# A Mamba cross block and a ternary FFN: the FFN row tile in fixed places over two scan periods, and three buffers for weight chunks

**Profile.** The page is one execution under the profiler, slowest core; times in us unless marked ns, Lnnn a source line. Parts: engine busy times, 40 slices in busy tenths (PEclk is TensorE's granted clock), DMA queues, the critical chain, the costliest instruction groups (busy, mean ns, idle before and its releaser), DMA issues.

```text
span 936.7 us, 7751 instructions
## 1 busy us (share of the span) xinstructions
PE 629.2 (67%) x2258; PEld 234.7 (25%) x2258; DVE 715.1 (76%) x873; ACT 522.4 (56%) x750; POOL 470.2 (50%) x229
## 2 busy tenths in 40 slices
PE   6436647586678686858685867767676756656775
PEld 3101113333233132313131312222222212222332
DVE  2389786898786979797888788788989798854552
ACT  3577735645557556464747474646564656344552
POOL 1054534344274748473747466474757475643422
PEclk9756767777677797878788787868686869787897
DMA  3699613427420102043101111233111110000000
GB/s 86 137 341 275 218 29 119 129 67 230 143 90 23 35 10 53 6 131 74 45 24 35 33 35 34 62 98 79 34 34 34 35 34 23 1 11 11 13 12 22
DMA packets 38553, 68.06 MB, mean 73 GB/s; under 512 B 10816, under 2 KB 13376, under 8 KB 36336
## 3 DMA queue, kind: packets, MB, share of 16 engines
q1 hardware_dynamic: 38512, 67.57, 25.2%
HBM read 46.32 MB, written 4.46 MB: 54 GB/s over the span
## 4 chain that ended last, share of the span: by engine, by line
PE 35%; DVE 30%; ACT 12%; issue 11%; DMA 9%; SPq 2%; POOL 0%; POOLq 0%; ACTq 0%; DVEq 0%
DVE hb L910 12%; DVE dbu_ps L901 8%; PE ring L1304 8%; PE y_ps L1284 8%; PE ring L1359 7%; PE du_ps L1273 6%; DMA x<-in_L_ffn_w_dram 4%; DMA dl_rep<-delta 3%; ACT dA L676 3%; PE ring L1222 2%; DMA h<-in_L_ffn_w_dram 2%; PE y_ps L1295 2%; DVE u L856 2%; SPq L393 1%; PE ring L1348 1%
## 5 line engine op out<-in xcount | busy, mean ns | idle before, releaser
L540 POOL TENSOR_TENSOR hb<-hb,c_rep 128x2048 f32<-128x2048 f32 x64 | 289.6, 4525 | 315.3 <-DVE hb L910 306.8
L910 DVE TENSOR_TENSOR_SCAN hb<-dA,dbu_ps 128x1024 f32<-128x1024 f32 x128 | 291.8, 2280 | 8.8 <-ACT dA L676 3.7
L1273 PE MATMUL du_ps<-du,sel_q 32*128 32x512 f32 x128 | 103.0, 895 | 220.5 <-DVE dbu_ps L901 220.4
L676 ACT ACTIVATE dA<-dl_rep,a_neg 128x511 f32<-128x511 f32 x256 | 161.9, 709 | 15.4 <-DMA dl_rep<-delta 12.3
L901 DVE TENSOR_TENSOR dbu_ps<-du_ps,b_rep 128x1024 f32<-128x1024 f32 x128 | 157.0, 1226 | 6.1 <-PE du_ps L1273 3.9
L1284 PE MATMUL y_ps<-hb,sel_s 128*32 128x512 f32 x512 | 142.7, 709 | 0.0
L1273 PEld LDWEIGHTS du_ps<-du,sel_q 32*128 32x128 f32 x128 | 25.1, 243 | 260.5 <-issue 251.9
L525 POOL TENSOR_TENSOR h<-h,g3b 128x1024 f32<-128x1024 f32 x24 | 55.9, 2352 | 66.2 <-ACT work L740 66.2
L687 ACT ACTIVATE h<-ring,deq 128x512 f32<-128x512 f32 x48 | 33.0, 687 | 100.1 <-PE ring L1304 100.1
L1359 PE MATMUL ring<-w3T,hT 128*128 128x512 fp8e4 x256 | 75.6, 462 | 5.8 <-issue 4.6
L1304 PE MATMUL ring<-w2T,a12T 128*128 128x512 fp8e4 x256 | 71.0, 403 | 10.9 <-DVE h L925 10.9
(11 more groups left out here) (140 smaller groups left out, 916.4 us busy)
## 6 DMA issues: line engine op xcount, KB each, us to landing
dl_rep<-delta SPq DMA_DIRECT2D x256, 64.0 KB, 2.0
h<-in_L_ffn_w_dram SPq DMA_DIRECT2D x12, 1024.0 KB, 5.5
x<-in_L_ffn_w_dram SPq DMA_DIRECT2D x12, 1024.0 KB, 6.2
xt<-in_x_dram SPq DMA_DIRECT2D x16, 256.0 KB, 3.5
b_rep<-bc_scratch SPq DMA_DIRECT2D x16, 256.0 KB, 4.5
c_rep<-bc_scratch SPq DMA_DIRECT2D x16, 256.0 KB, 5.6
x<-in_x_dram SPq DMA_DIRECT2D x4, 1024.0 KB, 7.4
out_dram<-x SPq DMA_DIRECT2D x16, 256.0 KB, 2.3
```

Source lines behind the costliest of these rows:

```text
L540: g.tensor_tensor(hb[:, s % 4, :, :], hb[:, s % 4, :, :], c_rep[:, :, :], ALU.mult)\
L676: ins = a.activation(dA[:, s % 2, i, 1:L], dl_rep[:, s % 2, 1:L], ACT.Exp, scale=a_neg[:, s % 16, i:i + 1])
L910: v.tensor_tensor_scan(hb[:, s % 4, 2 * half:2 * half + 2, :].rearrange("p a l -> p (a l)"), dA[:, s % 2, 2 * half:2 * half + 2, :].rearra ...
L1273: mm(du_ps[:, :], sel_q[rows, :], du[rows, k % 2, :], start=True, stop=True).then_inc(du_bc, 1)
```

**Starting point.**

- median of 3 runs (lowest to highest): 931.42 us (929.79 to 937.34)
- the profiled execution: 939.2 us, span 936.7 us
- busy: VectorE (DVE): 715.1 us (76%)
- busy: TensorE (PE): 629.2 us (67%)
- busy: ScalarE (ACT): 522.4 us (56%)
- busy: GpSimd (POOL): 470.2 us (50%)
- first and last scan on VectorE start at: 46.7 and 814.0 us
- a period in the middle (from one update of x1 by the scan's output, at 504.10 us, to the next, at 554.53 us): 50.4 us
- wait of the residual addition (line 1019) for the down product behind the last scan: 18.2 us, 4 times, of 49.1 us in the whole span
- chain that ended last, by engine: PE 35%, DVE 30%, ACT 12%, issue 11%, DMA 9%

**Task.**

```python
# x: (4, 512, 512), ctx: (4, 512, 256); DI = 512 channels, DS = 16 states
x = x + tanh(g_xattn) * ssm(ctx, layernorm(x), ...)
x = x + tanh(g_ffn) * ffn(layernorm(x), ...)

def ssm(hidden, z, ...):
    u = silu(causal_conv4(in_proj_w @ hidden^T) + conv_b)
    dt_lo, Bm, Cm = split(x_proj_w @ u)
    delta = softplus(dt_proj_w @ dt_lo + dt_proj_b)
    A = -exp(A_log)
    state = state * exp(delta * A) + (delta * u) * Bm      # over 512 steps, 16 states for each channel
    y = sum_n(state * Cm) + D * u
    return y * silu(z)

def ffn(x, ...):                                           # 2048 rows, H = 2048
    return linear_bit(silu(linear_bit(x, w1, g1)) * linear_bit(x, w2, g2), w3, g3)

def linear_bit(x, w, g):
    xq = round to 8 bits, one scale for each row, of g * rmsnorm(x)
    wq = round(tanh(w / mean|w|)) * arctanh(mean|w|)       # ternary weights
    return xq @ wq^T
```

**Change tried.**

- The row tile's stages (normalise, gains, quantise, transpose, gate and up products, hidden scales, quantise, transpose, down product, output) get new places. Gate and up products of all four column chunks come in quarter 3 of the tile's first period, instead of half there and half in quarter 0 of the next. The up product (`mul_up`) of chunks 0 and 1 is done on VectorE at the end of quarter 3, that of 2 and 3 in quarter 0. The down product moves from quarter 3 to quarter 2, its addition from quarter 0 to quarter 3.
- The input projection, the convolution's taps, the silu of z and u and the softplus move too: `in_proj` from quarter 2 to quarter 0, the silus from the start of quarter 0 to the end of quarter 3.
- `sum_states(2k)` moves from quarter 2 to quarter 3, behind two of the four gate and up products; the skip term becomes a step of its own in quarter 1.
- Weight chunks have three buffers (`h` and two of `x1`) instead of two; the absolute sums are spread 0, 2, 2, 3, 3, 2 over the first six steps instead of two each; some first loads come later.
- In the tail, rows get buffers and scales of their own (in the free `dA` and `b_rep`), normalise runs two tiles ahead, hidden quantise and gate silu are interleaved, the last product with C and the gains of tile 12 are done on VectorE.

The diff, cut to its core:

```diff
+WB = 3
...
 def abs_chunks(s):
 
-    return [2 * s, 2 * s + 1] if s < WCH // 2 else []
+    first = (0, 0, 2, 4, 7, 10, WCH)
+    return range(first[s], first[s + 1]) if s + 1 < len(first) else []
...
-            return x1[:, 2, :, :] if j % 2 else h[:, :].rearrange("p (t d) -> p t d", t=4)
+            return x1[:, j % WB, :, :] if j % WB else h[:, :].rearrange("p (t d) -> p t d", t=4)
...
+        def rows_of(ft):
+
+            if ft <= TAIL:
+                return a12[:, :, :]
+            j = ft - TAIL - 1
+            return dA[:, j // 2, 2 * (j % 2):2 * (j % 2) + 2, :]
+
+        def rows_T(ft):
+
+            if ft <= TAIL:
+                return a12T[:, :, :, :]
+            return b_rep[:, 0, ft - TAIL - 1, :].bitcast(BF16).rearrange("p (m a b) -> p m a b", m=2, a=ET)
 
...
                     s = Q * k + q
                     if s >= 1:
                         times_c(s - 1)
+                    if q == 0 and gt >= 0:
+                        h_gain(gt, 0)
+                        h_gain(gt, 1)
                     if q == 1:
+                        if gt >= 0:
+                            hidden_rstd(gt)
+                        if k + 1 < KQ:
+                            mul_du(k + 1)
                         z_rstd(k)
-                        if gt >= 0:
-                            h_gain(gt, 0)
-                            h_gain(gt, 1)
-                            hidden_rstd(gt)
                         if f >= 0:
                             row_rstd(f)
-                    if q == 2:
-                        if k + 1 < KQ:
-                            mul_du(k + 1)
-                        if f >= 0:
                             mul_gains(f)
-            times_c(Q * KQ - 1)
             h_gain(TAIL - 1, 0)
+            row_rstd(TAIL)
             h_gain(TAIL - 1, 1)
             hidden_rstd(TAIL - 1)
-            row_rstd(TAIL)
-            mul_gains(TAIL)
-            row_rstd(TAIL + 1)
+            for ft in range(TAIL + 1, NT):
+                row_rstd(ft)
+            mul_gains(TAIL + 1)
             for ft in range(TAIL, NT):
-                if ft + 1 < NT:
-                    mul_gains(ft + 1)
+                if ft + 2 < NT:
+                    mul_gains(ft + 2)
                 h_gain(ft, 0)
                 h_gain(ft, 1)
                 hidden_rstd(ft)
-                if ft + 2 < NT:
-                    row_rstd(ft + 2)
...
-                    if q == 0:
+                    if q == 2:
+                        if f >= 0:
+                            normalise(f)
                         if g >= 0:
-                            for c in range(4):
-                                gate_silu(g, c)
-                        if k >= 1:
-                            silu_z(k - 1)
-                        if k == 1:
-                            silu_u(ET)
-                        if k >= 1 and k + ET < KQ:
-                            silu_u(k + ET)
-                        if k >= 1:
-                            a.preload_act_table_set(EXP_LN)
+                            evac_hT(g)
+                    if q == 3 and f >= 0:
+                        evac_aT(f)
                     if s + 1 < Q * KQ:
                         exps(s + 1)
-                    if q == 1:
-                        if et == ET - 1 and b + 1 < B:
-                            xproj_evac(b + 1)
+                    if q == 0:
+                        if k + AHEAD < KQ:
+                            tap(k + AHEAD)
                         if g >= 0:
                             square_sum(g, 0)
                             square_sum(g, 1)
+                        if et == ET - 1 and b + 1 < B:
+                            xproj_evac(b + 1)
+                    if q == 1:
                         if k + 1 < KQ:
                             softplus(k + 1)
-                    if q == 2:
-                        if k + AHEAD < KQ:
-                            tap(k + AHEAD)
-                        if f >= 0:
-                            normalise(f)
                         if g >= 0:
                             quant_hidden(g)
-                    if q == 3:
-                        if et == 2 and b + 2 < B:
-                            ctx_evac(b + 2)
-                        if g >= 0:
-                            evac_hT(g)
-                        if f >= 0:
-                            quant(f)
+                    if q == 2 and f >= 0:
+                        quant(f)
+                    if q == 3 and et == 2 and b + 2 < B:
+                        ctx_evac(b + 2)
                     if TERN_AT < s <= TERN_AT + WCH:
 
                         c = s - TERN_AT - 1
@@ -795,8 +804,17 @@
                             filled(act, ("wT", c, i))
                             a.activation(wT_dst(c, i), wT_src(c, i), ACT.Sign, bias=minus_magic[:, :], saturate=False)\
                              .then_inc(wT_done, 1)
-                    if q == 3 and f >= 0:
-                        evac_aT(f)
+                    if q == 3:
+                        if f >= 0:
+                            for c in range(4):
+                                gate_silu(f, c)
+                        silu_z(k)
+                        if k == 0:
+                            silu_u(ET)
+                        if k + AHEAD < KQ:
+                            silu_u(k + AHEAD)
+                        if k + 1 < KQ:
+                            a.preload_act_table_set(EXP_LN)
                     for c in abs_chunks(s):
                         act.wait_ge(*chunk_ld(c))
                         a.activation(chunk_buf(c), chunk_buf(c), ACT.Abs, accum_out=wsum[:, c:c + 1])\
@@ -804,29 +822,35 @@
                     if s == TERN_AT - 1:
                         act.wait_ge(w_scale, 1)
                         a.activation(at[:, 6, :], at[:, 5, :], ACT.Ln).then_inc(at_ln, 1)
-            for c in range(4):
-                gate_silu(TAIL - 1, c)
-            silu_z(KQ - 1)
-            square_sum(TAIL - 1, 0)
-            square_sum(TAIL - 1, 1)
+            last = TAIL - 1
+            square_sum(last, 0)
+            square_sum(last, 1)
             normalise(TAIL)
-            quant_hidden(TAIL - 1)
-            evac_hT(TAIL - 1)
+            quant_hidden(last)
             quant(TAIL)
+            evac_hT(last)
+            normalise(TAIL + 1)
             evac_aT(TAIL)
             for ft in range(TAIL, NT):
-                if ft + 1 < NT:
-                    normalise(ft + 1)
-                for c in range(4):
-                    gate_silu(ft, c)
-                if ft > TAIL:
-                    quant_hidden(ft - 1)
+                more, late = ft + 1 < NT, ft > TAIL
+                gate_silu(ft, 0)
+                if ft + 2 < NT:
+                    normalise(ft + 2)
+                gate_silu(ft, 1)
+                if more:
+                    quant(ft + 1)
+                if late:
+                    quant_hidden(ft - 1, [0])
+                gate_silu(ft, 2)
+                if late:
+                    quant_hidden(ft - 1, [1])
+                gate_silu(ft, 3)
+                if late:
                     evac_hT(ft - 1)
+                if more:
+                    evac_aT(ft + 1)
                 square_sum(ft, 0)
                 square_sum(ft, 1)
-                if ft + 1 < NT:
-                    quant(ft + 1)
-                    evac_aT(ft + 1)
             quant_hidden(NT - 1)
...
+            def last_times_c():
+
+                s = Q * KQ - 1
+                dve.wait_ge(scan_done, 2 * (s + 1))
+                dve.wait_ge(ld_c, 64 * B)
+                v.tensor_tensor(hb[:, s % 4, :, :], hb[:, s % 4, :, :], c_rep[:, :, :], ALU.mult).then_inc(hc_last, 1)
...
                     add_input(s, 0)
-                    if q == 0 and o >= 0:
-                        output(o)
-                    if q == 1 and k >= 1:
-                        gated_y(k - 1)
-                    if q == 2 and g >= 0:
-                        max0 = hidden_max(g, 0)
-                    if q == 3 and f >= 0:
-                        quant_scales(f)
+                    if q == 0 and g >= 0:
+                        mul_up(g, 2)
+                    if q == 1 and g >= 0:
+                        hidden_max(g, 0)
+                    if q == 2:
+                        if f >= 0:
+                            row_bias(f)
+                        if g >= 0:
+                            evac_hT(g)
+                    if q == 3 and g >= 0:
+                        output(g)
                     scan(s, 0)
-                    if q == 0:
-                        dve.wait_ge(ld_xt[k % 2], 16 * (k // 2 + 1))
-                        st = mark(v.bn_stats(zst[:, :], xt[:, k % 2, :]))
-                    if q == 2 and f >= 0:
-                        row_bias(f)
-                    if q == 3 and g >= 0:
-                        evac_hT(g)
                     add_input(s, 1)
-                    if q == 0:
```

(248 more changed lines are left out.)

164 lines of the change are left out of this document (84 added, 80 removed).

**Outcome.** The kernel now needs 7.5% less time.

The changed kernel takes 864.14 us (median of 4 runs, 862.25 to 865.91), the kernel before 933.81 us in the same comparison. The ratio is 0.9255, with a 95% interval of 0.9206 to 0.9303: 7.4% faster. The profiled execution has a span of 860.5 us against 936.7 us, 76.2 us less.

| stage | before | after | saved |
|---|---|---|---|
| ahead of the first scan | 46.7 | 44.5 | 2.2 |
| periods 0 to 3 (weights, no FFN) | 185.0 | 165.3 | 19.7 |
| periods 4 to 15 (with FFN), to the start of the last scan | 582.4 | 542.8 | 39.6 |
| from there to the end | 122.7 | 108.0 | 14.7 |

What follows compares the result with a forecast made beforehand. VectorE was taken to set the pace in the periods (42.20 of 50 us busy) and latency to bound the tail. Savings of 42, 5 and 10 us sum to 57; 931 less 57 gives 874 us, range 846 to 908.

Steps and rivals of the forecast that it cites:

- The tail: Behind the last scan, some 123 us bounded by latency: statistics done ahead and rows' own buffers were to save 10 us.
- The periods with FFN: Twelve scan periods: of about 8 us of VectorE waits in each, 3.5 us were to go, 42 us in all.
- One step of the split: In the periods, gated y was to go on waiting some 2 to 3 us each for the sums of states.
- New waits at the broadcast: In each period, 1 us of new VectorE waits behind broadcasts was expected.
- The strongest rival: Fixed places chain four engines through broadcasts behind gate products; a period gains about 1 us, 945 us; slower given 0.09.
- The start: At the start, three buffers were to take part of the weight wait and the queueing around it: 5 us.
- Two of the three terms: The forecast's three savings: 42 us in twelve periods, 5 us at the start, 10 us behind the last scan.

**Why the prediction was right.**

933.81 us became 864.14 us, 7.4% less; 874 us were forecast, in a range of 846 to 908. The main cause is that VectorE, which sets the pace in the periods, waits less: its idle time fell by 45.2 us in the twelve periods with FFN and by 21.1 us in the four ahead of them. The largest part that a run shows is the down product a quarter ahead of its addition, 22.3 us. The sums for gated y and the exponentials, which no longer make VectorE wait, are worth 21.0 us as measured on the old order, and the third weight buffer with its loading and reading order 14 to 20 us. The tail, which no run took apart, gave 14.7 us.

- The periods with FFN, forecast at 42 us, gave 39.6 us. Two causes carry them. With the down product alone put back from quarter 2 to quarter 3, right ahead of its addition, the changed kernel took 887.41 us, and these periods 22.3 us more. The other is the path of gated y and the exponentials: in the kernel before, gated y moved one scan later changed nothing (935.85 against 935.55 us), and with the exponentials also put ahead of the silus the kernel took 916.61 us against 935.5, with 21.0 us less in these periods. The weight buffers add 3.5 us here: so much more these periods took in the changed kernel with two buffers. The three sum up to 46.8 us, above the 39.6 us, so they overlap or something took 7 us back; the second was measured on the old order, and in the new one it was not undone.
- The 42 us were 3.5 us in each of twelve periods, a figure that was not added up from its parts. The addition's wait of 49.1 us, 14 times, is 3.5 us each, but 18.2 us of it stand behind the last scan; in the twelve periods it was 30.9 us, 2.6 each, and all of it went.
- One step of the split was wrong. The forecast said that gated y, which multiplies the sums of states, would go on waiting 2 to 3 us a period, as the sums stand behind gate products and the input projection. Its wait fell from 20.7 to 0.9 us over twelve periods. The gate and up products ahead of the sums now start earlier, and the input projection there takes 1.88 us. In the seventh period with FFN, counted from the start of the first scan of quarter 0 (535.82 us before, 492.74 after), the last of these products started 7.6 us later before and at the same moment after. The sums ended 12.2 us later before (548.02) and 6.3 us later after (499.04), so gated y, at 500.09 us, found them done:

```profile
544.39 3.63 PE L1284 MATMUL y_ps<-hb,sel_s 128*32 128x512 f32 x16
```

```profile
495.41 3.63 PE L1342 MATMUL y_ps<-hb,sel_s 128*32 128x512 f32 x16
```

The forecast did not name the exponentials of the next quarter either, a second wait that ends nearly together with the first: with gated y alone moved, VectorE waited 16.2 us for them. The silus ahead of them have moved into quarter 3, so they too end early.
- New waits at the broadcast were forecast at 1 us a period; they are 18.7 us in twelve, 1.6 each. 6.5 us of waits for the sum of squares on ScalarE were not forecast, and VectorE's busy time, forecast to stay, rose by 5.7 us. Together that is 18.9 us more than the 12 forecast, against 19.8 us that gated y gave and was not expected to give. The two misses nearly cancel: that these periods came within 2.4 us of their 42 is partly luck.
- The strongest rival was a chain of four engines through the broadcast, with 945 us. Its waits exist, but at 1.6 us a period they are small. Its 1 us a period does not follow from its own figure, since 2 us more in each of four broadcasts would be 8 us a period.
- The start was mis-sized: forecast 5 us, measured 2.2 us ahead of the first scan, which is within what that stage varies by itself (3.5 us), and 19.7 us in periods 0 to 3. The forecast took about half of VectorE's wait for chunks on one of the two buffers, 9.8 us. The second buffer has its own line in the waits, 8.6 us, which it left out. The kernel before with three buffers, the spread sums and the later first loads alone gained 20.4 us, 4.8 us of it in the periods with FFN, and both lines, 18.4 us together, were gone; the changed kernel with two buffers again lost 13.9 us, with 12.6 us of such waits back. With the change the DMA share in periods 0 to 3 had risen from 0.56 to 0.62, the rate from 177 to 197 GB/s. Another 6 us of these periods (185.0 less 179.0 with two buffers in the changed kernel) belong to the new places of the other work.
- The tail, forecast at 10 us, gave 14.7 us. No run took it apart. By the traces, TensorE's busy time there fell from 81.83 to 72.07 us: the gate and up products of two column chunks of tile 11 and the down product of tile 10 now end ahead of it, and one more sum of states stands behind it. So part of the tail's gain is work moved across the start of the last scan. VectorE's wait for TensorE in the up products of the last tiles fell from 17.3 to 1.8 us, that for the silu on ScalarE rose from 1.5 to 7.8, and the addition's fell from 18.2 to 13.2. Which edit of the tail gave what is open.

Two of the three terms were sized within 5 us. The start, 17 us too low, is the largest part of what separates the forecast sum of 57 us from the 76.2 us between the two profiled executions; by the medians the difference is 69.7 us.

**What to carry to other kernels.**

A wait of the engine that sets the pace is not the price of what it waits for. Ask first which wait would end next: moving gated y alone gave nothing, since the exponentials ended just behind it, and both moved together gave 18.9 us. Where several waits lie in one quarter, undo them together. A product that takes 6 us on another engine can stand a whole quarter ahead of its reader, which gave 22.3 us here; look then at what stands behind it, as a broadcast behind it came 0.73 us late for VectorE in one period.

Busy time can hold waits. Three instructions that took 3.9 us in place of 1.28 put 7.8 us on VectorE's busy time, with no more work done.

Where loads rotate through several buffers, the waits for them stand in one line for each buffer: add them up. Here the sum, 18.4 us, was close to the 20.4 us that a third buffer and a spread reading order gained.

**What the runs showed of the hardware.**

The clock that TensorE was granted followed its own idling within a period, and the order of work decides which matmul pays. Before, the input projection came behind 2.71 us of idleness and a short broadcast; after, it comes directly behind gate products. The timeline of PE before, with the next broadcast too, and then after:

```profile
501.94 1.32 PE L1273 MATMUL du_ps<-du,sel_q 32*128 32x512 f32 x2 [2.71 <-DVE dbu_ps L901]
503.18 3.41 PE L1245 MATMUL ring<-ctxT,w_inT 128*128 128x512 f32 x4
513.97 2.04 PE L1273 MATMUL du_ps<-du,sel_q 32*128 32x512 f32 x2 [7.37 <-DVE dbu_ps L901]
```

```profile
447.89 1.03 PE L1362 MATMUL ring<-w2T,a12T 128*128 128x512 fp8e4 x4
448.76 1.88 PE L1301 MATMUL ring<-ctxT,w_inT 128*128 128x512 f32 x4
```

The same four matmuls take 3.41 or 1.88 us. The granted clock before, in the windows of that input projection, of the broadcast at 513.97 and of gate products (length, busy time of PE, PEld, DVE, ACT, POOL, clock, DMA share, GB/s):

```profile
503.20:506.60 3.40, 3.40 (x5) 1.16 (x4) 2.75 (x8) 3.34 (x8) 3.40 (x2) 0.57 0.30 81
513.90:516.00 2.10, 2.03 (x3) 0.56 (x3) 2.10 (x2) 0.00 (x0) 2.02 (x3) 0.50 0.24 59
...
535.00:544.00 9.00, 7.91 (x34) 3.02 (x33) 8.85 (x10) 2.44 (x4) 1.20 (x1) 1.00 0.01 3
```

0.50 is the lower level, 1.2 GHz, here behind 7.37 us of idleness; 1.00 is 2.4 GHz, in gate products directly behind a down product. The input projection before ran at a mean of 0.57, most of it at the lower level. Over the whole span the input projection fell from 931 to 649 ns a matmul, while the down product rose from 462 to 503 ns; the idle time just before its matmuls had grown from 5.8 to 22.7 us. The Trainium skill, "TensorE: Matmul & The Clock Gate", Part 1, says of the gate that "the default state is throttled, and activity releases the throttle"; the trace agrees, with 0.50 in the window behind 7.37 us of idleness and 1.00 in the dense one. TensorE's busy time fell by 41.6 us in all (629.2 to 587.6), and none of it is added to the gain above: it is not the engine that sets the pace, and what it gives back shows only in earlier broadcasts and sums. How much of the gain comes that way no run separates.
